# A fused decoder kernel: sum of squares split from its normalising, value projection and gates' logarithm moved in the engines' orders

**Profile.** One profiled execution on the slowest core, in us unless ns is written; L12 is line 12 of the kernel. 1 busy time (PEld: TensorE's weight loads), 2 busy tenths in 40 slices (PEclk: granted clock), 3 DMA queues, 4 the chain that ended last, 5 costly groups with the idle time before them and its releaser, 6 DMA issues. The chain is left out here.

```text
span 3209.5 us, 60029 instructions
## 1 busy us (share of the span) xinstructions
PE 2694.1 (84%) x22080; PEld 1832.8 (57%) x22080; DVE 2408.0 (75%) x5922; ACT 1487.2 (46%) x2593; POOL 1198.0 (37%) x1761
## 2 busy tenths in 40 slices
PE   0788988888898888889888889888889898889875
PEld 0455555665665556656566656556666556656553
DVE  5577778787777877777777777787777777777754
ACT  0334554444555444455534455544445544455543
POOL 2344333334433343443333443334343333443321
PEclk9999999999999999899989899999889888899987
DMA  3111110111111011111011111101111101111100
GB/s 112 46 44 45 46 36 20 40 44 46 47 45 35 19 44 44 46 46 43 25 29 44 46 46 43 32 21 46 44 46 45 37 14 45 45 46 43 31 16 6
DMA packets 125114, 128.43 MB, mean 40 GB/s; under 512 B 30484, under 2 KB 111768, under 8 KB 124568
## 3 DMA queue, kind: packets, MB, share of 16 engines
q1 hardware_dynamic: 100248, 74.22, 8.4%
q0 software_dynamic: 24576, 50.38, 6.4%
HBM read 18.85 MB, written 4.98 MB: 7 GB/s over the span
## 5 line engine op out<-in xcount | busy, mean ns | idle before, releaser
L803 ACT ACTIVATE probs<-scores 128x768 f32<-128x768 f32 x512 | 402.3, 813 | 291.7 <-PE scores L1542 252.1
L626 POOL TENSOR_TENSOR o_sb<-arena 128x512 f32<-128x512 f32 x128 | 132.9, 1038 | 628.5 <-DVE arena L1094 628.5
L762 ACT ACTIVATE tanh_a<-work 128x512 f32<-128x512 f32 x256 | 152.9, 597 | 425.4 <-PE work L1466 422.3
L1466 PE MATMUL work<-w_k,xh 128*128 128x512 f16 x1024 | 305.2, 380 | 36.3 <-DVE arena L1094 36.3
L1094 DVE SCALAR_TENSOR_TENSOR arena<-tanh_a,work 128x512 f32<-128x512 f32 x256 | 173.0, 685 | 177.2 <-ACT tanh_a L762 177.2
L1540 PE MATMUL scores<-arena 128*128 128x256 f16 (+1 forms) x1024 | 264.9, 268 | 2.8 <-DMA arena<-o_sb 2.8
L1541 PE MATMUL scores<-q,k 70*128 70x256 f16 (+3 forms) x1024 | 254.9, 269 | 0.0
L692 POOL DMA_DIRECT2D q<-o_sb x128 | 69.5, 543 | 446.9 <-ACT o_sb L793 446.7
L1557 PE MATMUL pv<-vs,probs 128*128 128x65 f32 x1024 | 227.0, 309 | 3.0 <-ACT probs L803 2.8
L1558 PE MATMUL pv<-vs,probs 128*128 128x65 f32 x1024 | 227.7, 309 | 0.0
L1559 PE MATMUL pv<-vs,probs 128*128 128x65 f32 x1024 | 226.3, 307 | 0.0
(11 more groups left out here) (334 smaller groups left out, 7310.0 us busy)
## 6 DMA issues: line engine op xcount, KB each, us to landing
arena<-arena SPq DMA_DIRECT2D x512, 64.0 KB, 2.3
arena<-o_sb POOLq DMA_DIRECT2D x512, 64.0 KB, 2.2
k<-arena SPq DMA_DIRECT2D x256, 64.0 KB, 2.1
q<-o_sb POOLq DMA_DIRECT2D x256, 64.0 KB, 2.0
x_load<-in_L_attn_x SPq DMA_DIRECT2D x32, 128.0 KB, 2.1
x_keep<-in_L_attn_x SPq DMA_DIRECT2D x32, 128.0 KB, 2.1
out<-x_keep SPq DMA_DIRECT2D x32, 128.0 KB, 1.8
arena<-in_L_attn_kconv_w SPq DMA_DIRECT2D x1, 2048.0 KB
```

Source lines behind the costliest of these rows:

```text
L626: pool.tensor_tensor(ksq[:, t, lo:lo + HALF], ks[:, t, lo:lo + HALF], ks[:, t, lo:lo + HALF], ALU.mult).then_inc(k_squared.sem, 1)
L762: act.activation(tanh_a[:, n % 2, :], bank[:], ACT.Tanh, scale=0.5).then_inc(tanh_kg.sem, 1)
L803: act.activation(probs[kept][:], score_banks[slot][:, :, 0:3 * P], ACT.Exp).then_inc(scores_read[slot], 1)
L1466: last = pe.matmul(out_ap, lhs(a, j), rhs(b, j), start=start and n == 0, stop=stop and n == total - 1)
```

**Starting point.**

| | before |
|---|---|
| time, median of 3 (lowest to highest) | 3249.41 us (3216.35 to 3250.9) |
| time of the profiled execution | 3211.25 us |
| its span | 3209.5 us |
| mean granted TensorE clock | 0.916 of full |
| TensorE (PE) busy | 2694.1 us (84%) |
| VectorE (DVE) busy | 2408.0 us (75%) |
| ScalarE (ACT) busy | 1487.2 us (46%) |
| GpSimd (POOL) busy | 1198.0 us (37%) |

**Reference program.**

```python
x = x + _layernorm(_L0_attn_ref(_layernorm(x), ...))      # 16 heads of 64, gated
x = x + _layernorm(_L0_ffn_ref(_layernorm(x), ...))       # attention of 16 heads of 8, then 4 experts
...
# in _L0_attn_ref
k = silu(conv(x @ Wk)); v = silu(conv(x @ Wv)); q = x @ Wq
log_fgate = log_sigmoid(x @ Wf + bf); cum = cumsum(log_fgate)
out = softmax(q k^T * scale + cum_t - cum_s) v
out = rms_normed(out) * silu(x @ Wg) @ Wo
...
# in _L0_ffn_ref
h = _rms(x, n1_w); x = x + attention(h)
xf = _rms(x, n2_w)                                        # x2 is x here
logits = xf @ gate_w.T; wts = top_2_of(softmax(logits))
moe = wts[0] * o0(xf) + wts[1] * o1(xf) + wts[2] * o2(xf) + wts[3] * o3(xf)
return x + moe
```

**Change tried.** VectorE's reduction of x2's squares becomes a stage of its own (`sum_x2`), ahead of the layer norm of x; the normalising keeps its place after the fifth copy but now stands ahead of the gate units g10 and g11 instead of behind them, and the residual of the second attention stands ahead of the statistics of x. The first part of the gates' logarithm moves behind the second value unit. On TensorE the value projection of the second attention (`vv`) moves behind the turning of the fourth unit (k0, q0, k1, q1), and on ScalarE its copy and the fetch of the exponential's table move with it.

```diff
--- before.py
+++ after.py
@@ -928,8 +928,8 @@
                 tanh_kg_of("k10"), ("C", copy_hT), project_q("q10"), tanh_kg_of("k11"), project_q("q11"), attend_b(4, 5), ("C", copy_qk), ("B", lambda s: copy_outT_b(s, 0)),
                 attend_b(6, 7), ("E", fetch_gelu), gelu_of("e2a", h2a), gelu_of("e3a", h3a),
                 ("A", lambda s: tanh_of_v(s, 3)), ("B", lambda s: copy_outT_b(s, 1)), turn("kT", k_turned, 0),
-                gelu_of("e0", h0), turn("qT", q_turned, 0), gelu_of("e2b", h2b), ("C", copy_v), turn("kT", k_turned, 1),
-                gelu_of("e3b", h3b), turn("qT", q_turned, 1), gelu_of("e2c", h2c), ("E", fetch_exp), turn("kT", k_turned, 2),
+                gelu_of("e0", h0), turn("qT", q_turned, 0), gelu_of("e2b", h2b), turn("kT", k_turned, 1),
+                gelu_of("e3b", h3b), turn("qT", q_turned, 1), ("C", copy_v), gelu_of("e2c", h2c), turn("kT", k_turned, 2), ("E", fetch_exp),
                 turn("qT", q_turned, 2), attend_a(0),
                 turn("kT", k_turned, 3), attend_a(1), turn("qT", q_turned, 3), ("B", copy_aT), attend_a(2, 3),
                 attend_a(4), tanh_kg_of("g00"), tanh_kg_of("g01"),
@@ -1281,9 +1281,11 @@
                     dve.tensor_tensor(x2[:, t, MUTE:], bank[:, 0:D - MUTE], x2[:, t, MUTE:], ALU.add)\
                        .then_inc(work_freed[slot], 1)
 
-            def normalize_b(seg):
+            def sum_x2(seg):
                 dve.wait_ge(x2_squared.sem, seg.of(x2_squared, 1))
                 dve.tensor_reduce(ss_f[:], x2_sq[:], X, ALU.add).then_inc(x2_summed.sem, 1)
+
+            def normalize_b(seg):
                 dve.wait_ge(x2_rms.sem, seg.of(x2_rms, 2))
                 for t in range(TT):
                     dve.tensor_scalar(xf[:, t, :], x2s[seg.offset["B"] % 2][:, t, :], rs_f[:, t:t + 1], None, ALU.mult)\
@@ -1410,12 +1412,12 @@
                 turn("kT", k_turned, 1), turn("qT", q_turned, 1), gelu_lo("e0", h0), turn("kT", k_turned, 2),
                 turn("qT", q_turned, 2), gelu_lo("e3b", h3b), ("B", outputs_b), turn("kT", k_turned, 3), turn("qT", q_turned, 3),
                 gelu_lo("e2c", h2c), copy(0), ("C", root_b), copy(1), ("E", lambda s: mix(s, (0, 1, 2, 3))),
-                ("E", stats_of_out), copy(2), ("X", stats_x), ("B", residual_b), ("E", finish), copy(3),
-                silu_kg("g00"), silu_kg("g01"), ("X", layernorm_x), copy(4), silu_kg("g10"), silu_kg("g11"),
-                ("B", normalize_b), ("X", split_xT), copy(5), ("X", gates), ("C", pads), ("B", split_xfT),
+                ("E", stats_of_out), copy(2), ("B", residual_b), ("X", stats_x), ("E", finish), copy(3),
+                silu_kg("g00"), silu_kg("g01"), ("B", sum_x2), ("X", layernorm_x), copy(4), ("B", normalize_b),
+                silu_kg("g10"), silu_kg("g11"), ("X", split_xT), copy(5), ("X", gates), ("C", pads), ("B", split_xfT),
                 ("A", lambda s: sum_o(s, 0)), copy(6), ("C", first_norm), ("B", route),
-                ("B", swiglu), ("A", lambda s: sum_o(s, 1)), copy(7), ("X", gates_log_first), ("A", lambda s: sum_o(s, 2)),
-                ("A", root_o), ("A", scale_o), silu_v(0), silu_v(1), silu_v(2), ("X", gates_log_rest), ("A", split_y))
+                ("B", swiglu), ("A", lambda s: sum_o(s, 1)), copy(7), ("A", lambda s: sum_o(s, 2)),
+                ("A", root_o), ("A", scale_o), silu_v(0), silu_v(1), ("X", gates_log_first), silu_v(2), ("X", gates_log_rest), ("A", split_y))
 
 
         @block.tensor
@@ -1779,8 +1781,8 @@
                 scores_of_b(2, 3), values_of_b(0), project_a("k10"), ("C", turn_h), project_a("q10", "k11", "q11"),
                 scores_of_b(4, 5), project_b("qk", 0, 2 * D), values_of_b(1), scores_of_b(6, 7), on_x("e2a", l1),
                 on_x("e3a", e3d, P), project_v(3), values_of_b(2), values_of_b(3),
-                k_unit(0), on_x("e0", up0), q_unit(0), deeper("e2b", l2, "e2a", h2a), project_b("vv", 2 * D, 3 * D),
-                k_unit(1), deeper("e3b", e3u, "e3a", h3a), q_unit(1), deeper("e2c", l3, "e2b", h2b), k_unit(2), q_unit(2),
+                k_unit(0), on_x("e0", up0), q_unit(0), deeper("e2b", l2, "e2a", h2a),
+                k_unit(1), deeper("e3b", e3u, "e3a", h3a), q_unit(1), project_b("vv", 2 * D, 3 * D), deeper("e2c", l3, "e2b", h2b), k_unit(2), q_unit(2),
                 attend_a(0), ("B", turn_values_b), k_unit(3), attend_a(1), q_unit(3), ("B", turn_out), attend_a(2),
                 ("E", experts_down), attend_a(3), ("B", output_b), attend_a(4), project_a("g00", "g01"),
                 attend_a(5), project_a("g10", "g11"), ("X", turn_x), attend_a(6), ("X", gate_logits), ("B", turn_xf),
```

**After the run.** Faster: a run takes 3.7% less time than it did.

The changed kernel takes 3113.14 us (median of 4 runs, 3108.99 to 3114.36). The kernel before, run beside it, takes 3232.88 us (4 runs, 3214.12 to 3250.9). The ratio is 0.9628, with a 95% interval of 0.9554 to 0.9702: 3.7% faster.

What follows compares the result with a forecast made beforehand. TensorE was taken to set the pace, busy 84% of the span and idle mostly behind VectorE. 2.4 plus 1 us in 30 blocks, about 100 us, plus perhaps 20 of clock, took 3249 to near 3130 us, range 3070 to 3205.

Steps and rivals of the forecast that it cites:

- The total: Whole kernel: 3249 us less 120, near 3130 us, from about 100 us of waits and perhaps 20 us of clock.
- The two normalising multiplies: VectorE's normalising of x2, ahead of the split of xT: 4.03 us should become about 2.2, only GpSimd's first multiply holding it.
- The step that was misjudged: Gate logits' wait for the low half of xT: net 2.4 us of the 3.7 us per block expected gained.
- The turn of xT: TensorE's turn of xT, behind the last two gate units: expected over 1 us later, as the price of the change.
- The later value projection: Second attention on TensorE: 39.0 us wait for the fourth value unit should go, ScalarE's copies come sooner; 1 us per block.
- Moving the first part of the gates' logarithm: Gates' logarithm on VectorE: priced at nothing, as a shift within VectorE's order.
- Some clock regained: TensorE in the stretches with shortened waits: perhaps 20 us, by 128x256 matmuls going from 0.42 to 0.27 us.

**Why the prediction was right, and where its steps were not.**

The main cause of the 3.7% is that two moves took idle time from TensorE, which no longer waits so long for VectorE; no work was removed. In the profiled executions TensorE's idle time fell by 92.9 us, of 102.3 us that the span lost. VectorE's part of the change (the sum of x2's squares early, the normalising ahead of the last two gate units) took 46 us of idle time away when it was made alone, and the kernel took 3162.33 us against 3218.09 (ratio 0.9814). Moving the value projection alone took 38 us of idle time away, and the kernel took 3182.5 us against 3218.09 (0.99).

Within VectorE's part it is the early sum that pays. With the sum and the residual early and everything else as before the kernel took 3104.42 us against 3213.13 (ratio 0.9681); with the normalising ahead of the gate units and the sum still late it took 3218.99 us (1.0032). That the early sum alone comes near the ratio of the whole change is no proof that it explains the whole: most of what it gains alone is a higher clock of TensorE, which the change does not have (last point below).

How the early sum works. GpSimd waits for the sum before it can take the root and go on to two multiplies of the attention output, 1.90 and 2.17 us long. Before, that wait was 9.09 us in the period shown:

```profile
1632.76 0.19 POOL L595 TENSOR_TENSOR xf<-xf,eps_xf 128x2 f32<-128x2 f32 x1 [9.09 <-DVE xf L1286]
```

The multiplies then ran exactly against the two normalising multiplies of VectorE. Those took 4.03 us and ended with GpSimd's, and TensorE's gate logits waited 3.7 us per block behind them. When GpSimd's multiplies were held back until the normalising was done, the two took 0.48 us: most of the 4.03 us was waiting for GpSimd. With the early sum GpSimd's wait falls to about 2 us. With nothing else moved, its first multiply runs while VectorE works on gate units, which read PSUM and are not slowed (1.33 us for two), and only its second meets the normalising (2.47 us for the pair). In the change the normalising stands ahead of these gate units and meets the first multiply (2.10 us), while the second waits for the gate units. The Trainium skill, page "SBUF — State Buffer", section "Who interferes with whom", says that VectorE and GpSimd share a pair of SBUF ports as an exclusive lock held for a whole instruction, so that the one that comes second blocks, and that a VectorE instruction with at most one SBUF input, outside its two-port modes, does not contend. These traces agree with it: 0.28 us for a multiply alone, 1.9 to 2.2 us where a GpSimd multiply was under way, 0.7 us for a gate unit either way. That the normalising multiplies run in a two-port mode no run here shows directly.

Point by point:

- The total, 3249 less 120, near 3130 us: measured 3113.14 against 3232.88, 120 us less. Right; that the difference agrees so closely is in part luck. Forecast were about 100 us of waits and 20 of clock; the profiled executions lost 92.9 us of idle and 9.4 of busy time, 102.3 in all. The rest lies within the scatter of the kernel before (3214.12 to 3250.9 us), whose later runs had medians of 3218.09 and 3213.13 us.
- The two normalising multiplies, 4.03 us, should take about 2.2: measured 2.10. Right, and by the cause named, that only one GpSimd multiply is left to meet.
- The step that was misjudged is what this gain was credited to. The prediction put it down to the early sum and the new place ahead of the last two gate units together, and counted the later turn of xT as a price that leaves 2.4 us per block. The new place is worth nothing by itself. With the order changed alone the multiplies also took 2.10 us, but the turn of xT waited 102.4 us in all instead of 28.6, and the kernel took 3218.99 us against 3213.13 (ratio 1.0032). With the sum early and the old order the kernel took 3104.42 us (0.9681, interval to 0.9737); with both, and nothing else, 3162.33 us against 3218.09 (0.9814, interval from 0.9763). So the new place gives back part of what the early sum brings, in these kernels without the other two moves.
- The turn of xT should come over 1 us later: its wait rose from 28.6 to 65.5 us in 31 blocks, 1.2 us each. Right. What was left out of the sum are the waits behind it: the routing product (2.3 to 19.3 us) and the second expert gate product (3.6 to 17.4). Of the 109.8 us that the gate logits no longer wait, 67.7 came back in these three places. That leaves 42 us, 1.4 per block and not 2.4, of idle time in this stretch.
- The later value projection should bring 1 us per block, 30 us: its wait of 39.0 us is gone, and alone the move brought 36 us. Right.
- Moving the first part of the gates' logarithm was priced at nothing: alone 3213.11 us against 3218.09, ratio 0.9985 with 1 inside its interval. Right, but not because the move touches nothing: VectorE was busy 38 us less and TensorE idle 15 us less, and TensorE's busy time rose by 22.6 us in the same execution.
- Some clock regained should bring 20 us: wrong for the change. The mean granted clock was 0.916 before and 0.915 after (0.907 to 0.915 in its four runs), and TensorE's busy time fell by 9.4 us only. The 3.7 us wait went, but a 2.20 us wait at the turn of xT took its place, and about 1.2 us after it ended the same matmuls were slower again (two value products of 128x65 from 0.39 to 0.63 us, of 128x256 from 0.27 to 0.42): from 1685.6 to 1689.0 us the mean granted clock is 0.51 of full, up to 1685.4 it was 1.00, so TensorE runs at its lower level of 1.2 GHz instead of 2.4. The gain of the change is idle time, 92.9 of 102.3 us. With the early sum alone it is the other way round: 87 us of busy time and 29 us of idle time, at a mean granted clock of 0.947 (0.941 to 0.947 in its four runs). There, in the period shown, the long wait is split into four of 0.7 to 1.7 us, and the clock stays at its upper level past the gate logits and falls only at about the second expert product. That the split is what keeps the clock up is read from the trace and was not tested by a run of its own.

The parts multiply to 0.970 (0.9814 x 0.99 x 0.9985), the whole is 0.9628; the intervals are too wide to say that the parts help each other. In TensorE's idle time the parts of 46, 38 and 15 us add to 99, and the whole change took away 92.9. With the logarithm moved alone TensorE was busy 2716.7 us, 22.6 more than before, in about the same time; so a difference of some 20 us in busy time between single executions means little, and the 87 us of the early sum alone stand clear of it. A kernel with the early sum, the value projection moved and the gate units in their old place was not tried, nor was the residual's move without the sum's.

**What to carry to other kernels.**

When a short VectorE instruction takes many times its usual time, look for the GpSimd instruction that ends with it, and ask what released GpSimd at that moment: to start it earlier, under VectorE instructions that read PSUM, was worth 3.2% (most of it by a higher clock of TensorE), while to hold it back moved the collision to the next instructions and was worth 0.5%. Before a stage is moved ahead of others on an engine that works in order, look at who waits for those others; here the wait at the gate logits turned into one at the turn of xT. A reduction that only feeds another engine's small step was worth a stage of its own here, placed early.

**What the runs showed of the hardware that I had not expected.**

- Tiny VectorE instructions were stretched to about the end of a GpSimd multiply of 1.03 to 2.19 us: a 128x32 minimum took 2.04 us, casts of 128x256 took 1.18 us. Clear of GpSimd, casts take 0.28 us and 128x32 multiplies 0.19 us. Gate units, which read PSUM, took 0.7 us either way.
- Idle time of TensorE was followed by different clocks: in the periods shown, one wait of 3.7 us or of 2.2 us was followed by the lower clock within about 1.2 us, while waits of 0.92 and 0.72 us in its place were not. The kernel with the early sum alone has 64 us more TensorE idle time than the changed one (486.6 against 422.5), and still the shorter span (3093.3 against 3107.2 us). The two kernels differ in more than these waits, so the cause is not shown.
